# Adaptive mixing and quantised feed-forward layer on one Trainium2 core: another source for the mixing blocks of tiles 2 and 3, and another order of the first loads

## The chip, the cores and the metric

The kernel runs on one core of one Trainium2 chip. The metric is the device time of one execution in microseconds (us); of several runs the median is given. The time shown in a profile belongs to one execution of its own, recorded by the hardware profiler.

## The reference

The input x has 64 batches of 32 channels by 512 values. Each batch has a token between 0 and 15 that picks one of 16 mixing matrices of 32 by 32. The mixed rows then go through a gated feed-forward layer whose activations are quantised per row, and the result is added to x. The weights are whole numbers of at most 127 held in f32; cut to what matters:

```python
W = weights[condition]                                   # 64 matrices of 32x32
y = jnp.einsum('bct,bcd->bdt', x, W)                     # mix the channels of a batch
x_flat = y.reshape(-1, 512).astype(jnp.bfloat16)
qg, sg = _dynamic_quant(x_flat, inv_gate)                # round(xs / scale), scale = max|xs| / 127
qu, su = _dynamic_quant(x_flat, inv_up)
gate_out = (qg @ w_gate.T) * sg * s_wgate
up_out   = (qu @ w_up.T) * su * s_wup
inter = jnp.clip(jax.nn.silu(gate_out) * up_out, -10, 10).astype(jnp.bfloat16)
qi, si = _dynamic_quant(inter, inv_inter)
out = x + (qi @ w_down.T) * si * s_wdown
```

## The kernel before, in words

The 2048 rows are cut into 16 tiles of 128 rows, four batches to a tile. A tile passes through a pipeline of five engines, and each engine runs its own list of instructions in the order in which the program writes them; semaphores tie the lists together. For tile t:

- TensorE (PE) mixes: one product of the tile's x with a 128x128 matrix that has the four 32x32 blocks on its diagonal (`mix_all[:, t]`), into PSUM bank `y_ps` (`mix_in_batch`, L591). Two such banks alternate.
- ScalarE (ACT) copies y to bf16 (`y_out`, L269). GpSimd (POOL) multiplies it by the two smoothing vectors (`smooth`, L206, output `xs`). VectorE (DVE) takes the two row maxima (`amax_in`, L410), makes the scales (`scales`, L423) and their reciprocals (`reciprocals`, L428).
- ACT rounds both halves (`quantise`, L276, output `q`), PE transposes them (L597), ACT copies them out (`q_out`, L283), PE multiplies by the gate and up weights (`gate_up`, L613), DVE and ACT make the intermediate (L434, L288, L441), POOL clips and smooths it (`clip` L213, `smooth_mid` L222), DVE takes its maximum, POOL rounds it (`quantise_mid`, L229), PE transposes and multiplies by the down weights (L635, L650), DVE adds x (`down_out`, L448) and the SyncE queue (SP) stores.

An outer counter i runs on every engine and takes the stages of neighbouring tiles together; the lists near the start are written out by hand. Three things at the start matter here.

**The mixing blocks.** For tiles 0 to 3 (`EARLY = 4`) DVE makes row numbers out of tokens (L518), four gathers on POOL's own DMA queue fetch 128 rows of 32 values each (`gather_rows`, L234), and DVE and ACT copy the 32x32 pieces onto the diagonals (`place_upper` and `place_lower` for tiles 0 and 1; `place_pair`, L343, on ACT for tiles 2 and 3 together). For tiles 4 to 15 a fifth gather fetches the 64 whole matrices (`picked`, 64 rows of 4 KB, L244). SP writes them to `picked_dram` in DRAM (L175) and reads them back onto the diagonals with four transfers of small rows (L179). `mix_in_batch(4)` waits for these (`blocks_in`).

**The weights.** SP issues every large load in one row: x tiles 0 and 1; then, once `rows_in[0]` says that the first gather has landed, w_gate (L161), x2, w_up, x3, w_down, x4, x5; then the copy of `picked`. Gate and up weights are used as they come (the upper 16 bits of an f32 are the bf16). The down weights are multiplied by a scale and split into three bf16 parts: DVE does `fold(0)` on both halves (L456), which needs w_down, ACT copies each half out as the first part (`part_of_down`, L300), DVE subtracts (L461), and so on. In DVE's list `fold(0)` stands between the reciprocals of tile 0 and `amax_in(1)`. In ACT's list the two copies of the first part stand between `quantise(0)` and `y_out(2)`, those of the second between `quantise(1)` and `y_out(3)`.

**Keeping PE running.** Dummy products of an identity matrix (`keep_warm`, L562) fill PE's list at the start: 8 after the mix of tile 2, 8 after the two `folded` spreads, 16 after the transposes of tile 1.

The maxima of tiles 0 and 1 go to an SBUF buffer, `first_amax`; those of tiles 2 to 15 go to the first columns of the tile's own y bank in PSUM (`row_maxima`).

## Time and profile before

| | |
|---|---|
| median of 3 runs | 93.68 us (91.95 to 93.91) |
| the profiled execution, its own time | 88.77 us |
| its span, first to last instruction | 87.0 us |
| busy share of the span: PE, DVE, ACT, POOL | 81%, 79%, 72%, 74% |
| mean granted clock of PE | 0.976 |

The span starts with the first recorded instruction; all times of rows are counted from there. The profiled execution's own time is 1.8 us more than its span. It lies 4.9 us under the median of the three runs beside it, which carry no profile. In a row of the timeline the first number is the start in us, the second the time taken in us (of all instructions that the row merges), then engine, line and operation, and in brackets how long the engine had been idle and what ended that. SPq is the queue of SyncE, its number the time to issue a transfer and not to move the data.

### The profile page before, as it was taken

Reading aid. Unit: us, or ns where it says so; the run is one execution under the profiler, and the core shown is the slowest. Engines: PE = TensorE matmul, PEld = TensorE weight load, DVE = VectorE, ACT = ScalarE, POOL = GpSimd, SP = SyncE. Lnnn points to the kernel's source line nnn. Section 1 sums busy time; section 2 is a strip of 40 time slices with the busy share of each in tenths; the row PEclk is TensorE's granted clock in tenths of the full one; section 3 lists DMA queues with packets and bytes.
Section 4 is the critical chain, followed back from the end, with each engine's and each line's share of the span. In section 5 each row is a group of like instructions: output and inputs, shape, how many; then the busy total and the mean of one; then the engine's idle time right before and its main releaser. Section 6 shows DMA issues by size and latency. Waiting matters only on the chain.

```text
span 87.0 us, 1636 instructions
## 1 busy us (share of the span) xinstructions
PE 70.4 (81%) x493; PEld 44.3 (51%) x500; DVE 68.3 (79%) x140; ACT 63.0 (72%) x113; POOL 64.0 (74%) x76
## 2 busy tenths in 40 slices
PE   3979508992559599999999999999999795977550
PEld 3974505582246365665647566564756553633110
DVE  3614575967968797998999899899989998698730
ACT  4257339999369899898898989889898787531100
POOL 3577970457679999999999999999999955557200
PEclk9999998589999999999999999999999999999998
DMA  0817999423940431426165260320303023030453
GB/s 8 242 15 253 410 421 254 103 48 51 254 127 0 121 86 42 139 102 241 69 180 154 91 212 31 126 90 30 121 0 121 17 104 121 8 121 0 170 192 128
DMA packets 7225, 10.88 MB, mean 125 GB/s; under 512 B 2544, under 2 KB 2608, under 8 KB 7216
## 3 DMA queue, kind: packets, MB, share of 16 engines
q1 hardware_dynamic: 6864, 10.43, 36.5%
q0 software_dynamic: 208, 0.33, 1.5%
q8 instruction: 4, 0.07, 0.3%
q14 instruction: 5, 0.04, 0.2%
q10 hardware_dynamic: 144, 0.01, 0.1%
HBM read 6.31 MB, written 4.46 MB: 124 GB/s over the span
## 4 chain that ended last, share of the span: by engine, by line
POOL 42%; issue 27%; DMA 16%; PE 5%; SPq 3%; DVE 2%; ACT 1%; POOLq 1%
POOL xs L206 16%; DMA picked<-mix_w,tokens 8%; POOL clipped L213 8%; POOL qm L229 8%; POOL xm L222 6%; POOL rows L234 4%; DMA picked_dram<-picked 3%; SPq L179 3%; DMA mix_all<-picked_dram 2%; DMA tokens<-token 2%; PE y_ps L650 2%; PE y_ps L591 1%; PE gu_ps L613 1%; DVE res L448 1%; POOLq L42 1%
## 5 line engine op out<-in xcount | busy, mean ns | idle before, releaser
L206 POOL TENSOR_TENSOR xs<-y_bf,inv_in 128x1024 f32<-128x1024 bf16 x15 | 32.2, 2144 | 6.6 <-ACT y_bf L269 6.5
L591 PE MATMUL y_ps<-x_sb,mix_all 128*128 128x512 f32 x32 | 18.4, 658 | 8.3 <-issue 3.4
L276 ACT ACTIVATE q<-xs,rscale 128x512 f32<-128x512 f32 x32 | 21.3, 717 | 0.7 <-DVE rscale L428 0.3
L283 ACT ACTIVATE q_t<-qt_ps 128x1024 bf16<-128x1024 f16 x16 | 16.4, 1027 | 4.7 <-PE qt_ps L597 4.6
L650 PE MATMUL o_ps<-w_t,qm_t 128*128 128x512 bf16 x72 | 17.7, 379 | 0.8 <-ACT qm_t L295 0.5
L410 DVE TENSOR_REDUCE y_ps<-xs 128x2 f32<-128x1024 f32 x14 | 17.1, 1222 | 0.7 <-POOL xs L206 0.7
L613 PEld LDWEIGHTS gu_ps<-raw,q_t 128*128 128x128 bf16 x128 | 12.3, 97 | 9.8 <-issue 8.1
L613 PE MATMUL gu_ps<-raw,q_t 128*128 128x256 bf16 x128 | 17.2, 275 | 0.0
L222 POOL TENSOR_TENSOR xm<-clipped,inv_mid 128x256 f32<-128x256 bf16 x16 | 10.8, 674 | 1.4
L434 DVE TENSOR_TENSOR gu<-gu_ps,s_in 128x512 f32<-128x512 f32 x16 | 10.9, 683 | 0.7 <-PE gu_ps L613 0.7
L597 PE MATMUL qt_ps<-ident_f,q 128*128 128x128 f16 x128 | 10.2, 225 | 1.4 <-ACT q L276 1.4
L269 ACT ACTIVATE y_bf<-y_ps 128x512 bf16<-128x512 f32 x16 | 9.5, 592 | 1.6 <-PE y_ps L591 1.5
L229 POOL TENSOR_SCALAR qm<-xm,rscale 128x256 f32<-128x256 f32 x16 | 7.7, 482 | 3.9 <-DVE rscale L428 3.9
L650 PEld LDWEIGHTS o_ps<-w_t,qm_t 128*128 128x128 bf16 x78 | 7.0, 98 | 6.8 <-ACT qm_t L295 0.6
L441 DVE SCALAR_TENSOR_TENSOR inter<-gu,scale,gu_ps 128x256 bf16<-128x256 f32 x16 | 7.7, 480 | 3.2 <-ACT gu_ps L288 3.0
L591 PEld LDWEIGHTS y_ps<-x_sb,mix_all 128*128 128x128 f32 x32 | 5.0, 197 | 9.9 <-issue 9.3
L597 PEld LDWEIGHTS qt_ps<-ident_f,q 128*128 128x128 f16 x128 | 8.7, 101 | 2.4 <-ACT q L276 2.0
L448 DVE SCALAR_TENSOR_TENSOR res<-o_ps,scale,x_sb 128x512 f32<-128x512 f32 x13 | 9.7, 745 | 0.0
L295 ACT ACTIVATE qm_t<-qmt_ps 128x256 bf16<-128x256 f16 x16 | 5.9, 369 | 4.0 <-PE qmt_ps L635 4.0
L213 POOL TENSOR_SCALAR clipped<-inter 128x256 bf16<-128x256 bf16 x16 | 7.2, 452 | 2.1 <-DVE inter L441 0.8
L288 ACT ACTIVATE gu_ps<-gu,scale 128x256 f32<-128x256 f32 x16 | 7.6, 477 | 1.4 <-DVE gu L434 1.4
L234 POOL DMA_INDIRECT rows<-mix_w,row x4 | 4.0, 1002 | 2.3 <-DVE row L518 1.4
(61 smaller groups left out, 69.9 us busy)
## 6 DMA issues: line engine op xcount, KB each, us to landing
x_sb<-x SPq DMA_DIRECT2D x16, 256.0 KB, 2.7
out<-res SPq DMA_DIRECT2D x16, 256.0 KB, 2.0
raw<-w_gate SPq DMA_DIRECT2D x1, 512.0 KB, 3.6
raw<-w_up SPq DMA_DIRECT2D x1, 512.0 KB, 4.6
raw<-w_down SPq DMA_DIRECT2D x1, 512.0 KB, 6.5
picked_dram<-picked SPq DMA_DIRECT2D x1, 256.0 KB, 2.9
mix_all<-picked_dram SPq DMA_DIRECT2D x4, 48.0 KB, 2.3
rows<-mix_w,row POOLq DMA_INDIRECT x4, 3.4
```

What stands on the lines that cost most here:

```text
L206: nc.gpsimd.tensor_tensor(xs[t % N][:, :, :], y_bf[t % N][:, :].unsqueeze(1).to_broadcast([P, 2, T]), inv_in[:, :, :], ALU.mult).then_inc( ...
L213: nc.gpsimd.tensor_scalar(clipped[t % N][:, :], inter[t % N][:, :], LIMIT, -LIMIT, ALU.min, ALU.max).then_inc(clip_done, 1)
L222: nc.gpsimd.tensor_tensor(xm[t % N][:, :], clipped[t % N][:, :], inv_mid[:, :], ALU.mult).then_inc(xm_done, 1)
L229: nc.gpsimd.tensor_scalar(qm[t % N][:, :], xm[t % N][:, :], rscale[:, t + LAG, 2:3], ROUND_TO_F16, ALU.mult, ALU.add).then_inc(qm_done, 1)
L276: nc.scalar.activation(q[t % N][:, m, :], xs[t % N][:, m, :], ACT.Copy, bias=ROUND_TO_F16, scale=rscale[:, t, m:m + 1]).then_inc(q_done, 1)
L283: nc.scalar.activation(q_t[t % N][:, :, :, :], qt_ps[t % 2][:, :, :, :], ACT.Copy, bias=-float(OFFSET)).then_inc(qt_out, 1)
L410: nc.vector.tensor_reduce(row_maxima(t)[:, 0:2], xs[t % N][:, :, :], AX.X, ALU.max, apply_absolute_value=True).then_inc(amax_done, 1)
L434: nc.vector.tensor_tensor(gu[t % N][:, :, :], gu_ps[t % 2][:, :, :], s_in[:, :, :], ALU.mult).then_inc(gu_out, 1)
L591: nc.tensor.matmul(y_ps[t % 2][:, :], mix_all[:, t, :], x_sb[:, t * T:(t + 1) * T], start=True, stop=True).then_inc(y_done, 1)
L597: last = nc.tensor.transpose(qt_ps[bank][:, m, c, :], f16_low(q[p][:, m, c * P:(c + 1) * P]), ident_f16[:, :])
L613: last = nc.tensor.matmul(gu_ps[bank][:, m, :], q_t[p][:, m, c, :], w[m][:, c * I:(c + 1) * I], start=(j == 0 and c == 0), stop=(j == len( ...
L650: last = nc.tensor.matmul(bank[:, :], qm_t[p][:, c, :], w_t[j][:, 2, c * T:(c + 1) * T], start=(j == 0 and c == 0), stop=(j == PARTS - 1 a ...
```

## The change

Tile 2 no longer gets its blocks through a gather and ACT. SP reads the four tokens of tile 2 into a register (`value_load`; the token array gets 64 more columns for it) and issues four small transfers of 32x32 values straight from `mix_w` to the diagonal (`early_blocks`). They stand ahead of w_gate in SP's list, in place of the wait for `rows_in[0]`; they wait for the tokens and for the zeroing of `mix_all`. POOL gathers for tiles 0 and 1, then the 64 whole matrices, then for tile 3. ACT places tile 3 alone (`place_all`, four copies), and after `quantise(0)`. SP writes `picked_dram` right after x3 and ahead of x4, w_down and x5. The maxima of tile 0 and 1 go to two PSUM banks that are no longer needed, and `amax_in(1)` waits for ACT's fourth eviction. In the third step PE runs 28 dummy products in place of 8.

```diff
--- before.py
+++ after.py
@@ -26,6 +26,7 @@
     TC, IC = T // P, I // P
 
     EARLY = 4
+    GATHERED, BY_REGISTER = (0, 1, 3), (2,)
     WARM_UP = 14
     RES = 4
     AHEAD = 4
@@ -51,7 +52,7 @@
 
-        tokens = sb("tokens", [P, TILES + 1], I32)
+        tokens = sb("tokens", [P, TILES + 1 + B], I32)
         channel = sb("channel", [P, 1], I32)
         in_row = sb("in_row", [P, 1], I32)
         row = sb("row", [P, EARLY], I32)
@@ -112,13 +112,14 @@
 
         token_in, picked_in, picked_out = sem("token_in"), sem("picked_in"), sem("picked_out")
         cols_in, blocks_in = sem("cols_in"), sem("blocks_in")
-        rows_in = [sem(f"rows_in{t}") for t in range(EARLY)]
+        rows_in = {t: sem(f"rows_in{t}") for t in GATHERED}
+        early_in = {t: sem(f"early_in{t}") for t in BY_REGISTER}
         w_in = [sem(f"w_in{m}") for m in range(3)]
...
@@ -149,7 +150,7 @@
         @block.sync
         def _(sp):
             def load(t):
-                if t >= EARLY + AHEAD:
+                if t >= 2 * AHEAD:
                     sp.wait_ge(y_done, t - AHEAD + 1)
                 sp.dma_start(x_sb[:, t * T:(t + 1) * T], x_rows[t * P:(t + 1) * P, :]).then_inc(x_in[t], 16)
 
@@ -157,22 +158,32 @@
                 sp.wait_ge(res_done, t + 1)
                 sp.dma_start(out_rows[t * P:(t + 1) * P, :], res[t % RES][:, :]).then_inc(stored[t % RES], 16)
 
+            def early_blocks(t):
+
+                for j in range(PER):
+                    b = TILES + 1 + t * PER + j
+                    chosen = sp.value_load(tokens[0:1, b:b + 1], min_val=0, max_val=S - 1)
+                    sp.dma_start(mix_all[j * C:(j + 1) * C, t, j * C:(j + 1) * C],
+                                 mix_w[bass.ds(chosen, 1), :, :].rearrange("o c d -> (o c) d")).then_inc(early_in[t], 16)
+
             def load_weights(m, w):
                 sp.dma_start(raw[0][:, m, :], w).then_inc(w_in[m], 16)
 
             sp.dma_start(tokens[:, :], token).then_inc(token_in, 16)
             load(0)
             load(1)
-            sp.wait_ge(rows_in[0], 16)
+            sp.wait_ge(token_in, 16)
+            sp.wait_ge(mix_zero, 1)
+            early_blocks(2)
             load_weights(0, w_gate)
             load(2)
             load_weights(1, w_up)
             load(3)
-            load_weights(2, w_down)
-            load(4)
-            load(5)
             sp.wait_ge(picked_in, 16)
             sp.dma_start(picked_dram, picked[:, :]).then_inc(picked_out, 16)
+            load(4)
+            load_weights(2, w_down)
+            load(5)
             sp.wait_ge(picked_out, 16)
             sp.wait_ge(mix_zero, 2)
             for j in range(PER):
@@ -239,11 +250,12 @@
             diagonal(0, ident_f16)
             diagonal(1, ident_f32)
             pool.wait_ge(row_done, 1)
-            for t in range(EARLY):
-                gather_rows(t)
+            gather_rows(0)
+            gather_rows(1)
             pool.indirect_dma_start(picked[:, :], None, mix_w.rearrange("s c d -> s (c d)"),
                                     bass.IndirectOffsetOnAxis(ap=tokens[0:B, TILES:TILES + 1].bitcast(mybir.dt.uint32), axis=0)
                                     ).then_inc(picked_in, 16)
+            gather_rows(3)
             for i in range(TILES + 5):
                 if exists(i - 4):
                     smooth_mid(i - 4)
@@ -335,13 +347,12 @@
                     nc.scalar.activation(mix_all[j * C:(j + 1) * C, t, j * C:(j + 1) * C],
                                          rows[j * C:(j + 1) * C, t, :], ACT.Copy).then_inc(placed_lower, 1)
 
-            def place_pair():
-
-                for t in range(2, EARLY):
-                    act.wait_ge(rows_in[t], 16)
+            def place_all(t):
+
+                act.wait_ge(rows_in[t], 16)
                 for j in range(PER):
-                    nc.scalar.activation(mix_all[j * C:(j + 1) * C, 2:EARLY, j * C:(j + 1) * C],
-                                         rows[j * C:(j + 1) * C, 2:EARLY, :], ACT.Copy).then_inc(placed_pair, 1)
+                    nc.scalar.activation(mix_all[j * C:(j + 1) * C, t, j * C:(j + 1) * C],
+                                         rows[j * C:(j + 1) * C, t, :], ACT.Copy).then_inc(placed_all, 1)
 
             act.dma_start(cols[:, :], columns).then_inc(cols_in, 16)
             act.preload_act_table(ACT.Silu)
@@ -358,13 +369,14 @@
                     spread_to_sbuf(2, s_in[:, :, :].rearrange("p a b -> p (a b)"), s_in_ps)
                 if i == 1:
                     spread_to_sbuf(3, inv_mid[:, :], inv_mid_ps[:, 0:I])
-                    place_pair()
                 if exists(i - 2):
                     q_out(i - 2)
                 if exists(i - 3):
                     gate_silu(i - 3)
                 if exists(i - 1):
                     quantise(i - 1)
+                if i == 1:
+                    place_all(3)
                 if i in (1, 2):
                     for c in range(IC):
                         part_of_down(i - 1, c)
@@ -394,7 +406,7 @@
             def row_maxima(s):
 
                 if s < 2:
-                    return first_amax[:, s, :]
+                    return (inv_gate_ps, inv_mid_ps)[s][:, 0:3]
                 return y_ps[s % 2][:, 0:3] if s < TILES else last_amax[:, s - TILES, :]
 
             def amax_in(t):
@@ -406,6 +418,8 @@
                     nc.vector.tensor_reduce(row_maxima(0)[:, 1:2], xs[0][:, 1, :], AX.X, ALU.max,
                                             apply_absolute_value=True).then_inc(amax_done, 1)
                 else:
+                    if t == 1:
+                        dve.wait_ge(spread_evicted, 4)
                     dve.wait_ge(xs_done, t + 1)
                     nc.vector.tensor_reduce(row_maxima(t)[:, 0:2], xs[t % N][:, :, :], AX.X, ALU.max,
                                             apply_absolute_value=True).then_inc(amax_done, 1)
@@ -580,8 +594,10 @@
                 if t < 2:
                     pe.wait_ge(placed_upper, PER // 2 * (t + 1))
                     pe.wait_ge(placed_lower, PER // 2 * (t + 1))
-                elif t == 2:
-                    pe.wait_ge(placed_pair, PER)
+                elif t in BY_REGISTER:
+                    pe.wait_ge(early_in[t], 16 * PER)
+                elif t == 3:
+                    pe.wait_ge(placed_all, PER)
                 elif t == EARLY:
                     pe.wait_ge(blocks_in, 16 * PER)
                 if t >= 4:
@@ -694,7 +710,7 @@
                     for c in range(IC):
                         spread(2 * TC + 3 * IC, TC, folded[c])
                 if i in (2, 3):
-                    keep_warm(8, gu_ps[1][:, 0, :])
+                    keep_warm(8 if i == 2 else 28, gu_ps[1][:, 0, :])
                 if exists(i - 4):
                     gate_up(i - 4)
                 if exists(i - 3):
@@ -730,7 +746,7 @@
     arrays = {
         "x": x,
         "token": np.concatenate([np.repeat(token.reshape(-1, per).T, C, axis=0),
-                                 np.resize(token, P).reshape(P, 1)], axis=1),
+                                 np.resize(token, P).reshape(P, 1), np.tile(token, (P, 1))], axis=1),
         "mix_w": mix_w,
         "w_gate": transposed(inputs["L0_ffn_w_gate"]),
         "w_up": transposed(inputs["L0_ffn_w_up"]),
```

On SP's queue, between the first loads of x and the blocks of tiles 4 to 15, this stands in the kernel before (L161 loads weights, L154 tiles of x, L175 writes `picked_dram`, L179 reads it back):

```order
L163 DMA tokens<-token 128x17
L154 DMA x_sb<-x 128x512 x2
L161 DMA raw<-w_gate 128x1024
L154 DMA x_sb<-x 128x512
L161 DMA raw<-w_up 128x1024
L154 DMA x_sb<-x 128x512
L161 DMA raw<-w_down 128x1024
L154 DMA x_sb<-x 128x512 x2
L175 DMA picked_dram<-picked 64x1024
L179 DMA mix_all<-picked_dram 32x12x32 x4
```

and this in the changed one (the first block of the four is shown; L165 is the register load, L166 the small transfer, L170 the weights, L155 the tiles of x, L183 the write of `picked_dram`):

```order
L155 DMA x_sb<-x 128x512 x2
L165 TENSOR_LOAD tokens
L165 ISA x2
L166 ISA
L166 DMA mix_all<-mix_w 32x32
...
L170 DMA raw<-w_gate 128x1024
L155 DMA x_sb<-x 128x512
L170 DMA raw<-w_up 128x1024
L155 DMA x_sb<-x 128x512
L183 DMA picked_dram<-picked 64x1024
L155 DMA x_sb<-x 128x512
L170 DMA raw<-w_down 128x1024
```

Four register loads, twelve register instructions and four transfers now stand ahead of w_gate, and the write of `picked_dram` and one tile of x now stand ahead of w_down.

On ACT, from the first y copies to that of tile 2, in the kernel before (L269 copies y, L343 places tiles 2 and 3, L276 rounds, L300 makes the first part of the down weights):

```order
L269 ACTIVATE y_bf<-y_ps 128x512
L261 ACTIVATE inv_mid<-qt_ps 128x256
L343 ACTIVATE mix_all<-rows 32x2x32 x4
L276 ACTIVATE q<-xs,rscale 128x512 x2
L300 ACTIVATE w_t<-o_ps 128x512
L300 ACTIVATE w_t<-qmt_ps 128x512
```

and in the changed one (L354 places tile 3 alone, L312 makes the first part of the down weights):

```order
L281 ACTIVATE y_bf<-y_ps 128x512
L273 ACTIVATE inv_mid<-qt_ps 128x256
L288 ACTIVATE q<-xs,rscale 128x512 x2
L354 ACTIVATE mix_all<-rows 32x32 x4
L312 ACTIVATE w_t<-o_ps 128x512
L312 ACTIVATE w_t<-qmt_ps 128x512
```

The rounding of tile 0 has passed the placing; the two copies of the down weights still stand ahead of the next copy of y.

## Rows read from the trace of the kernel before

**Rows 1.** The page, part 1: busy us, share of the span, instructions

```profile
PE 70.4 (81%) x493; PEld 44.3 (51%) x500; DVE 68.3 (79%) x140; ACT 63.0 (72%) x113; POOL 64.0 (74%) x76
```

**Rows 2.** Timeline, POOL: start us, us, instruction, idle before and releaser

```profile
8.24 0.90 POOL L244 DMA_INDIRECT picked<-mix_w,tokens  x1 [0.30 <-issue]
...
10.28 2.14 POOL L206 TENSOR_TENSOR xs<-y_bf,inv_in 128x1024 f32<-128x1024 bf16 x1
...
16.43 2.15 POOL L206 TENSOR_TENSOR xs<-y_bf,inv_in 128x1024 f32<-128x1024 bf16 x1 [4.01 <-ACT y_bf L269]
...
20.02 2.14 POOL L206 TENSOR_TENSOR xs<-y_bf,inv_in 128x1024 f32<-128x1024 bf16 x1 [1.45 <-ACT y_bf L269]
...
22.80 0.67 POOL L222 TENSOR_TENSOR xm<-clipped,inv_mid 128x256 f32<-128x256 bf16 x1
...
24.52 2.14 POOL L206 TENSOR_TENSOR xs<-y_bf,inv_in 128x1024 f32<-128x1024 bf16 x1 [1.05 <-ACT y_bf L269]
...
32.20 2.15 POOL L206 TENSOR_TENSOR xs<-y_bf,inv_in 128x1024 f32<-128x1024 bf16 x1
```

**Rows 3.** Timeline, DVE, ACT and PE from 11 to 24 us, some rows

```profile
11.09 1.36 DVE L423 TENSOR_SCALAR scale<-first_amax 128x2 f32<-128x2 f32 x1
...
12.20 1.09 ACT L343 ACTIVATE mix_all<-rows 32x64 f32<-32x64 f32 x4 [2.64 <-DMA rows<-mix_w,row]
...
13.32 1.33 ACT L276 ACTIVATE q<-xs,rscale 128x512 f32<-128x512 f32 x2
...
13.94 0.70 DVE L456 TENSOR_TENSOR o_ps<-raw,o_ps 128x512 f32<-128x512 f32 x1 [1.28 <-DMA raw<-w_down]
...
14.67 0.60 ACT L300 ACTIVATE w_t<-o_ps 128x512 bf16<-128x512 f32 x1
...
15.76 0.59 ACT L269 ACTIVATE y_bf<-y_ps 128x512 bf16<-128x512 f32 x1
...
20.34 0.15 DVE L423 TENSOR_SCALAR scale<-y_ps 128x2 f32<-128x2 f32 x1
...
22.71 1.10 PE L591 MATMUL y_ps<-x_sb,mix_all 128*128 128x512 f32 x2 [2.51 <-DMA mix_all<-picked_dram]
...
23.85 0.60 ACT L269 ACTIVATE y_bf<-y_ps 128x512 bf16<-128x512 f32 x1 [1.38 <-PE y_ps L591]
```

**Rows 4.** Timeline, SP's queue: start us, us to issue

```profile
5.62 0.33 SPq L161 DMA_DIRECT2D raw<-w_gate  x1
...
5.99 0.43 SPq L154 DMA_DIRECT2D x_sb<-x  x1
...
7.41 0.51 SPq L161 DMA_DIRECT2D raw<-w_down  x1
...
15.25 0.49 SPq L175 DMA_DIRECT2D picked_dram<-picked  x1
...
18.18 2.81 SPq L179 DMA_DIRECT2D mix_all<-picked_dram  x4
```

**Rows 5.** DMA issues: count, KB each, us from issue to landing (x_sb: issued 5.99)

```profile
tokens<-token SPq DMA_DIRECT2D x1, 8.5 KB, 1.8
...
raw<-w_gate SPq DMA_DIRECT2D x1, 512.0 KB, 3.6
...
x_sb<-x SPq DMA_DIRECT2D x1, 256.0 KB, 3.8
...
raw<-w_down SPq DMA_DIRECT2D x1, 512.0 KB, 6.5
...
picked_dram<-picked SPq DMA_DIRECT2D x1, 256.0 KB, 2.9
...
picked<-mix_w,tokens POOLq DMA_INDIRECT x1, 7.0
```

**Rows 6.** Busy us by engine in 16 to 18 us, PE clock, DMA share, GB/s

```profile
16.00:18.00 2.00, 2.00 (x6) 0.71 (x5) 1.89 (x5) 2.00 (x4) 1.57 (x1) 0.54 0.60 131
```

**Rows 7.** Line L708, the load of the flag into a register of PE, ns

```profile
L708 PEldq TENSOR_LOAD <-flag x1: 484/484/484, 84.6 to 84.6; - x1
```

More of the change, by code:

```diff
@@ L73, in adaln_ffn @@
         x_sb = sb("x_sb", [P, TILES * T], F32)
-        first_amax = sb("first_amax", [P, 2, 3], F32)
         last_amax = sb("last_amax", [P, LAG, 3], F32)
@@ L120, in adaln_ffn @@
         channel_done, in_row_done, row_done = sem("channel_done"), sem("in_row_done"), sem("row_done")
-        placed_upper, placed_lower, placed_pair = sem("placed_upper"), sem("placed_lower"), sem("placed_pair")
+        placed_upper, placed_lower, placed_all = sem("placed_upper"), sem("placed_lower"), sem("placed_all")
         spread_done, spread_evicted = sem("spread_done"), sem("spread_evicted")
```

## The prediction

> **What bounds the kernel now.** I read the busy shares first, then the chain of work that ended last, then the timeline of POOL, and last the rows in which POOL waits. The shares alone say little: PE is at 81% and three more engines are near 75% [rows 1]. The timeline says more. From tile 4 on POOL gets through one tile in (32.20 − 24.52) / 2 = 3.84 us and shows no idle time ahead of the smoothing of tile 6 [rows 2]. POOL's work per tile is not touched by the change, so the end of the kernel moves by as much as the smoothing of tile 4 moves, which starts at 24.52. Everything is decided before that.
>
> POOL has three waits in the head, 4.01, 1.45 and 1.05 us, all ended by ACT's copy of y [rows 2]. What holds that copy back differs.
>
> *Tile 2, the 4.01 us.* ACT copies y of tile 2 at 15.76, and before it in its list come the placing (12.20 to 13.29), the rounding of tile 0 (13.32 to 14.65) and the two copies of the down weights from 14.67 on [rows 3]. Those copies wait for DVE's fold, which starts at 13.94 after a wait for w_down [rows 3], issued at 7.41 [rows 4] and 6.5 us under way [rows 5], so landed at 13.91. Two things are thus late together: ACT is free at 14.65, and w_down allows its first copy at 13.94 + 0.70 = 14.64.
>
> *Tile 3, the 1.45 us.* ACT simply works without a gap from the copies on. It follows rigidly from them.
>
> *Tile 4, the 1.05 us.* Its mix waits 2.51 us for the blocks read back from DRAM and starts at 22.71; ACT then waits 1.38 us for it [rows 3]. Without this wait POOL could start when `xm` of tile 0 is done, 22.80 + 0.67 = 23.47 [rows 2], plus 0.05. PE could start the mix once the scale of tile 2 frees the bank at 20.34 + 0.15 [rows 3]. So at most 1.0 us is to be had from the blocks.
>
> **The change part by part.** I call L the moment at which w_down lands, now 13.91. POOL's tile 2 starts at L + 2.5, tile 4 at L + 10.6, or at L + 9.6 without the wait for the blocks.
>
> *Wait for the blocks.* The gather of the 64 matrices is issued at 8.24 and takes 0.90 us of issue and 0.30 us of gap [rows 2]; with two gathers fewer ahead it goes out 2 × 1.2 = 2.4 us earlier, at 5.8. It now lands after 7.0 us [rows 5], among the weights. At worst it again takes 7.0 us and lands at 12.8. The path from there to the mix of tile 4 takes 22.71 − 15.25 = 7.5 us now [rows 3, 4], which gives 20.3 at the latest. PE can't take that mix before L + 6.6, over 20.4 for any L of today or later. The wait is gone: −1.0 us relative to L. What is late next is POOL itself.
>
> *Start of the weights.* Now w_gate is issued at 5.62 [rows 4], when the first gather is in. In the changed kernel SP starts on the blocks of tile 2 when the tokens are in, 0.74 + 1.8 = 2.54 [rows 5], and has four times a register load, three register instructions and a small transfer to issue. No row shows this on SP. The nearest load into a register takes 0.48 us on PE [rows 7]; an issue takes 0.33 to 0.51 us [rows 4], and the four small-row transfers take 2.81 us together, 0.70 each. From below a block is 0.48 + 0.33 = 0.81 us and w_gate goes out at 5.8, from above 0.48 + 0.70 with the register work at as much again as the load, 1.66 us, and it goes out at 9.2. I take 0.48 + 0.47 + 0.15 = 1.1 us, nearest to the plain rows, so 2.54 + 4.4 = 6.95: +1.3 us for L, from +0.2 to +3.6. The Trainium skill (DMA: Bandwidth & Descriptors, Latency and other measured facts) gives a floor of about 600 ns for a tensor_load; this trace's 484 ns on PE is under it, and by the page the sum would be an estimated 0.5 us longer.
>
> *Order of the queue.* Ahead of w_down now stand the write of `picked_dram` and x4. When that write runs alone, in 16 to 18 us, the DMA engines are 0.60 busy, 1.2 us of all 16 [rows 6]. x4 is 256 KB like x2, which lands 9.79 − 9.22 = 0.6 us after w_gate [rows 4, 5]. If the queue keeps its order both are paid in full: +1.8 us. Against that, the gather no longer competes with w_down. From w_gate's landing to w_down's pass 4.7 us for 1536 KB, where 0.57 us per 256 KB would be 3.4; so up to 1.3 us was lost to others. The early gather may fall in the pause before w_gate, so I credit 0.4 us, from 0 to 1.3.
>
> Together L moves by 1.3 + 1.8 − 0.4 = +2.7 us, to 16.6. From below: 0.2 + 1.8 − 1.3 = +0.7. From above: 3.6 + 1.8 = +5.4. There is a check from another side: if the gather lands only at 12.8, SP issues write, x4 and w_down by 13.8, and with w_gate's 3.6 us to landing L is 17.4.
>
> *Placing and rounding on ACT.* Tile 2's placing goes, tile 3's (four short copies, by 1.09 us at most) moves behind the rounding of tile 0. *First maxima in PSUM.* The scale of tile 0 takes 1.36 us from 11.09 on and ends at 12.45, when POOL's pass from 10.28 ends at 12.42; with a PSUM source the same takes 0.15 us [rows 2, 3]. So the rounding of tile 0 can start near 11.5 in place of 13.32, end near 12.9, and the placing near 14.0. All this ends before L + 0.7 = 17.3, when ACT makes its first copy of the down weights. I cost it at nothing: the cover is the wait for w_down. If that cover is gone it is worth 14.65 − 14.0, some 0.7 us.
>
> *Mix of tile 2, 28 dummy products.* x2 goes out behind w_gate at about 7.3 and, at 3.8 us, lands near 11.1; the mix and 28 products end by about 14.5, and the transposes of tile 0 by about 15.2. ACT takes them only after the first copies, at L + 2.3. Nothing is gained and nothing lost. After that PE has no work until ACT is there, so its clock may fall for a while later than now; between nothing and 0.5 us, and I take nothing.
>
> **Sum.** −1.0 + 2.7 = +1.7 us. The profiled execution would take 88.77 + 1.7 = 90.5 us, and with the same offset the median 93.68 + 1.7 = 95.4 us. The 4.9 us between the profiled execution and the median are unexplained and are the main reason for a broad range.
>
> **The rivals.**
>
> *w_down lands in time.* If its landing hardly moves, because four blocks cost little and the queue doesn't keep its order across engines, the wait for the blocks is a clean gain: 93.68 − 1.0 = 92.7. If it landed before 13.3 the cover would be gone too, and 0.7 us more would come from ACT: 92.0. For it: the gather leaves the busiest stretch. Against it: 512 KB more stand ahead of w_down. The Trainium skill (SBUF — State Buffer, Who interferes with whom) says that a tensor_scalar in a two-port mode and a GpSimd instruction block each other for their whole length. The trace agrees at one place, 1.36 us against 0.15; the head would have to be bound by this scale for the rule to give the time of this rival.
>
> *The copy through DRAM is what is long in runs without a profile.* If much of the 4.9 us lies between the gather and the blocks, the wait for them is longer there than 2.51 us, and the earlier gather gives back 2.4 us and more: about 93.68 − 3 = 90.7. Nothing in the profile speaks for it.
>
> *SP is the bound: slower by much.* The mechanism is the four register blocks. At 1.66 us each w_gate leaves 3.6 us later, L moves by 5.4 at most and, with the credit, 5.0: 93.68 + 5.0 − 1.0 = 97.7. It decides from 1.3 us a block on. For it: one issue of small rows is dear, 2.81 us for four. Against: those have far more rows.
>
> *No effect.* If L moves by 1.0 the two terms cancel, 93.7. This is the lower part of my own case.
>
> **How the numbers follow.** My case, L later by 0.7 to 4 us, 0.52; w_down in time 0.25 (92.0 to 92.7); the long copy 0.08; dear blocks 0.15. The predicted time is 95.4. Two per cent, about what a measurement of this kernel can tell from no change, are 1.9 us, so the bounds are 91.8 and 95.6. Of my case a little under half is above 95.6. Slower is 0.24 + 0.15 = 0.39, faster 0.08 and a part of the case in time, 0.15 together, and 0.46 remain for no difference. The range reaches from 92.0, the end of the case in time, to 97.7, the dear blocks.
>
> **What would show it.** Right: in the changed profile SP issues w_gate near 7.0 and w_down after `picked_dram`; w_down lands between 16 and 17.5; DVE's first fold waits for it longer than 1.28 us; POOL's wait before tile 2 grows to over 6 us, and the mix of tile 4 waits for the scale of tile 2 and not for a DMA; the first scale takes 0.15 us; POOL's rate stays 3.84 us. Wrong: w_down lands before 15, or tile 4's smoothing starts before 24.5, or POOL shows new waits after tile 5.

## The result, and the profile after

Ten runs of each kernel give a median of 92.55 us (91.89 to 93.92) for the changed kernel and 91.59 us (89.50 to 93.91) for the kernel before. The ratio is 1.026 (95% interval 1.019 to 1.034): the change makes the kernel slower, and whether by more than 2% is not settled. The ratio is taken over those runs that lie near each kernel's fastest; the medians stand 1.0% apart. The profiled execution of the changed kernel takes 92.97 us and its span is 91.0 us, against 88.77 and 87.0.

The timeline of POOL in the changed kernel, the smoothing of tiles 1 to 6, the rounding of tile 1's intermediate (33.53) and the clip of tile 2 (34.78):

```profile
9.64 2.13 POOL L217 TENSOR_TENSOR xs<-y_bf,inv_in 128x1024 f32<-128x1024 bf16 x1
...
19.69 2.14 POOL L217 TENSOR_TENSOR xs<-y_bf,inv_in 128x1024 f32<-128x1024 bf16 x1 [7.92 <-ACT y_bf L281]
...
23.42 2.14 POOL L217 TENSOR_TENSOR xs<-y_bf,inv_in 128x1024 f32<-128x1024 bf16 x1 [1.59 <-ACT y_bf L281]
...
26.83 2.13 POOL L217 TENSOR_TENSOR xs<-y_bf,inv_in 128x1024 f32<-128x1024 bf16 x1
...
30.89 2.13 POOL L217 TENSOR_TENSOR xs<-y_bf,inv_in 128x1024 f32<-128x1024 bf16 x1 [0.20 <-ACT y_bf L281]
...
33.53 0.48 POOL L240 TENSOR_SCALAR qm<-xm,rscale 128x256 f32<-128x256 f32 x1 [0.51 <-DVE rscale L442]
...
34.78 0.40 POOL L224 TENSOR_SCALAR clipped<-inter 128x256 bf16<-128x256 bf16 x1 [0.77 <-DVE inter L455]
...
36.26 2.14 POOL L217 TENSOR_TENSOR xs<-y_bf,inv_in 128x1024 f32<-128x1024 bf16 x1 [0.32 <-ACT y_bf L281]
```

POOL's wait before tile 2 has grown from 4.01 to 7.92 us, the 1.05 us before tile 4 is gone, and tile 4 starts at 26.83 in place of 24.52 [rows 2]. Four short waits have come after it, 0.20 us for y, 0.51 us for a reciprocal, 0.77 us for `inter` and 0.32 us for y, 1.8 us together: tile 6 follows tile 4 after 9.43 us where it was 7.68. From tile 6 to the end of the span it is 91.0 − 36.26 = 54.7 us, and was 87.0 − 32.20 = 54.8. So 2.3 us were lost ahead of tile 4 and 1.7 us between tile 4 and tile 6, and nothing later.

The timeline of all engines, the rows that answer to [rows 3, 4] (L470 is the first fold, L354 the placing of tile 3, L312 the copies of the down weights, L576 the dummy products):

```profile
7.47 0.42 SPq L170 DMA_DIRECT2D raw<-w_gate  x1
...
10.38 0.16 DVE L437 TENSOR_SCALAR scale<-gu_ps 128x2 f32<-128x2 f32 x1
...
10.90 0.88 SPq L170 DMA_DIRECT2D raw<-w_down  x1
...
12.02 0.96 ACT L354 ACTIVATE mix_all<-rows 32x32 f32<-32x32 f32 x4
...
12.28 1.96 PE L607 MATMUL y_ps<-x_sb,mix_all 128*128 128x512 f32 x2 [2.03 <-DMA x_sb<-x]
...
14.03 2.60 PE L576 MATMUL gu_ps<-ident_f 128*128 128x128 f16 x28
...
17.20 0.69 DVE L470 TENSOR_TENSOR o_ps<-raw,o_ps 128x512 f32<-128x512 f32 x1 [6.46 <-DMA raw<-w_down]
...
17.93 0.60 ACT L312 ACTIVATE w_t<-o_ps 128x512 bf16<-128x512 f32 x1 [4.95 <-DVE o_ps L470]
...
23.90 1.10 PE L607 MATMUL y_ps<-x_sb,mix_all 128*128 128x512 f32 x2 [0.43 <-DVE scale L437]
...
28.81 1.37 PE L607 MATMUL y_ps<-x_sb,mix_all 128*128 128x512 f32 x2 [2.26 <-DVE scale L437]
```

The fold waits 6.46 us for w_down, which has landed at 17.2, and ACT, done with its placing at 12.98, waits 4.95 us for the fold. The scale of tile 0 takes 0.16 us. The mix of tile 4 waits for DVE's scale, no more for a DMA. The mix of tile 5 waits 2.26 us for the next scale. In the kernel before it waited 1.03 us for it:

```profile
26.19 1.10 PE L591 MATMUL y_ps<-x_sb,mix_all 128*128 128x512 f32 x2 [1.03 <-DVE scale L423]
```

The four small transfers on SP's queue (their issue, with the register loads between them), and the DMA issues of the page with the time to landing, which answer to [rows 5]:

```profile
3.79 3.63 SPq L166 DMA_DIRECT2D mix_all<-mix_w  x4
```

```profile
raw<-w_down SPq DMA_DIRECT2D x1, 512.0 KB, 6.3
...
picked_dram<-picked SPq DMA_DIRECT2D x1, 256.0 KB, 5.6
...
tokens<-token SPq DMA_DIRECT2D x1, 40.5 KB, 2.1
...
picked<-mix_w,tokens POOLq DMA_INDIRECT x1, 3.7
```

The gather of the 64 matrices lands 3.7 us after its issue at 6.02, so at 9.7, and 5.5 us before its old time. Its copy then takes 5.6 us where it was 2.9, among the loads.

The windows of 20 to 29 and 29 to 33 us (busy us and instructions of each engine, PE's granted clock, DMA share, GB/s):

```profile
20.00:29.00 9.00, 5.39 (x51) 3.78 (x52) 7.46 (x16) 7.92 (x14) 7.16 (x6) 1.00 0.16 59
...
29.00:33.00 4.00, 3.96 (x20) 2.34 (x19) 2.41 (x4) 2.04 (x4) 3.64 (x4) 0.57 0.27 66
```

PE's clock is 1.00 and then 0.57 on average: for 3.4 of these 4 us it was granted 1.2 GHz of 2.4. Such a stretch is called a dip below. Just before, PE had been idle from 26.55 to 28.81.

### The profile page after: what moved, and what is told of

It is laid out like the page before. It is cut to its first block, busy times and chain, and to the rows that moved or that the text cites. A ratio compares the mean times of both kernels' runs of the same rounds, so it can differ in the third digit from the quotient of the medians.

```text
span 91.0 us, 1702 instructions
## 1 busy us (share of the span) xinstructions
PE 74.5 (82%) x513; PEld 46.7 (51%) x520; DVE 66.9 (74%) x140; ACT 63.1 (69%) x113; POOL 63.1 (69%) x75
## 4 chain that ended last, share of the span: by engine, by line
POOL 32%; issue 27%; DMA 13%; ACT 10%; PE 6%; DVE 6%; SPq 1%; POOLq 1%; DVEq 0%; ACTq 0%
POOL xs L217 12%; DMA raw<-w_down 7%; POOL qm L240 7%; POOL clipped L224 7%; POOL xm L233 4%; DMA picked<-mix_w,tokens 4%; ACT w_t L312 2%; DMA tokens<-token 2%; POOL rows L245 2%; ACT q L288 2%; PE gu_ps L629 2%; ACT q_t L295 2%; PE y_ps L666 2%; ACT y_bf L281 2%; PE y_ps L607 2%
## 5 line engine op out<-in xcount | busy, mean ns | idle before, releaser
L217 POOL TENSOR_TENSOR xs<-y_bf,inv_in 128x1024 f32<-128x1024 bf16 x15 | 32.1, 2141 | 10.1 <-ACT y_bf L281 10.0
L629 PE MATMUL gu_ps<-raw,q_t 128*128 128x256 bf16 x128 | 18.0, 283 | 2.7 <-ACT q_t L295 2.7
L629 PEld LDWEIGHTS gu_ps<-raw,q_t 128*128 128x128 bf16 x128 | 12.5, 99 | 12.6 <-issue 10.1
L300 ACT ACTIVATE gu_ps<-gu,scale 128x256 f32<-128x256 f32 x16 | 7.6, 475 | 1.9 <-DVE gu L448 1.9
L470 DVE TENSOR_TENSOR o_ps<-raw,o_ps 128x512 f32<-128x512 f32 x1 | 0.7, 695 | 6.5 <-DMA raw<-w_down 6.5
```

What stands on the lines that cost most here:

```text
L217: nc.gpsimd.tensor_tensor(xs[t % N][:, :, :], y_bf[t % N][:, :].unsqueeze(1).to_broadcast([P, 2, T]), inv_in[:, :, :], ALU.mult).then_inc( ...
L629: last = nc.tensor.matmul(gu_ps[bank][:, m, :], q_t[p][:, m, c, :], w[m][:, c * I:(c + 1) * I], start=(j == 0 and c == 0), stop=(j == len( ...
```

## The experiments

Each line gives, from the profile of the run, when the first fold starts (L, the landing of w_down where it is waited for), when POOL starts the smoothing of tiles 2, 4 and 6, and the span, in us; then the median of all its runs, that of the kernel before measured beside it, and the ratio of the two, taken like the ratio above. k_down_leads has no ratio: one of its six runs took 87.52 us and the five others 90.52 to 92.42.

| kernel | L | tile 2 | tile 4 | tile 6 | span | median | before | ratio |
|---|---|---|---|---|---|---|---|---|
| before | 13.94 | 16.43 | 24.52 | 32.20 | 87.0 | 91.59 | | |
| changed | 17.20 | 19.69 | 26.83 | 36.26 | 91.0 | 92.55 | 91.59 | 1.026 |
| a_down_ahead | 17.07 | 19.57 | 26.87 | 35.98 | 90.8 | 91.63 | 91.49 | 1.022 |
| b_blocks_last | 16.81 | 22.49 | 32.45 | 42.03 | 96.8 | 99.17 | 91.49 | 1.111 |
| c_both | 14.55 | 18.18 | 27.35 | 37.45 | 92.3 | 94.70 | 91.49 | 1.067 |
| g_warm | 18.29 | 20.78 | 27.93 | 35.87 | 90.7 | 92.31 | 91.49 | 1.041 |
| k_down_leads | 12.12 | 15.28 | 24.75 | 33.66 | 88.4 | 91.12 | 91.98 | |
| h_before_down_first | no wait | 15.92 | 24.30 | 32.05 | 86.8 | 89.39 | 91.98 | 0.981 |
| e_psum_maxima | 14.02 | 16.51 | 25.68 | 33.36 | 88.1 | 90.09 | 91.98 | 0.989 |
| j_8_products | 18.53 | 21.02 | 28.31 | 36.30 | 91.0 | 92.27 | 91.98 | 1.020 |
| n_k8 | 11.68 | 15.17 | 23.81 | 31.50 | 86.3 | 88.20 | 90.02 | 0.978 |
| n_k8_warm | 12.25 | 15.17 | 24.97 | 33.31 | 88.1 | 88.59 | 90.02 | 0.988 |
| p_no_registers | no wait | 15.63 | 23.69 | 33.14 | 87.9 | 90.72 | 90.02 | 1.014 |
| q_before_warm | 13.81 | 16.30 | 24.59 | 32.28 | 87.0 | 88.89 | 90.02 | 0.994 |

In every line the span is that of tile 6 plus 54.7 to 54.9 us. In the changed kernel, a, g and j, which have the register blocks first and the late w_down, tile 4 starts 9.6 to 9.8 us after L, for L from 17.07 to 18.53.

From tile 4 to tile 6 the lines fall in two groups. In six of them (changed, a, b, c, k, p) PE waits 2.26 us ahead of the mix of tile 5, a dip begins within 1.3 us of that mix's start, and tile 6 follows tile 4 after 8.9 to 10.1 us. In the other eight that wait is 0.36 to 1.39 us, there is no dip there, and it is 7.7 to 8.3 us.

**a_down_ahead.**

```diff
+            load_weights(2, w_down)
             sp.wait_ge(picked_in, 16)
             sp.dma_start(picked_dram, picked[:, :]).then_inc(picked_out, 16)
             load(4)
-            load_weights(2, w_down)
             load(5)
```

> The changed kernel with one edit: w_down is issued right behind x3, ahead of the wait for the gather and of the write of picked_dram and x4. Theory (the landing of w_down, L, sets the head): the 1.2 us of the write and the 0.6 us of x4 go from L, 17.2 becomes about 15.4, and the smoothing of tile 4 on POOL starts at L + 9.6 = 25.0 instead of 26.8; 1.8 us faster than the changed kernel, about +0.6 us against the kernel before. The mix of tile 4 still waits for the scale of tile 2 and not for a DMA. Rival (the order of the queue costs nothing, the late start of w_gate does it all): L stays near 17. Rival (the copy must stand early or the blocks are late): the mix of tile 4 waits over 1 us for a DMA.

The issue of w_down, the mix of tile 2 and the first fold in its timeline:

```profile
9.18 0.53 SPq L170 DMA_DIRECT2D raw<-w_down  x1
...
13.60 2.08 PE L607 MATMUL y_ps<-x_sb,mix_all 128*128 128x512 f32 x2 [3.59 <-DMA x_sb<-x]
...
17.07 0.70 DVE L470 TENSOR_TENSOR o_ps<-raw,o_ps 128x512 f32<-128x512 f32 x1 [6.40 <-DMA raw<-w_down]
```

w_down was issued 1.7 us earlier than in the changed kernel and landed at the same time: the size that was expected was missed in the profiled run. In that run x2 came late too (PE waits 3.59 us for it, against 2.03), so the DMAs were slower before w_down was reached. The median, 91.63, is 0.9 us under the changed kernel's, but was measured at another time; against the kernel before the ratio is 1.022 (1.011 to 1.034), near the changed kernel's. That the order on the queue is worth 1.8 us is not shown.

**b_blocks_last and c_both.** In b the blocks stand behind x5; in c w_down stands behind x3 and the blocks behind it. In both w_gate waits for the first gather.

```diff
-            sp.wait_ge(token_in, 16)
-            sp.wait_ge(mix_zero, 1)
-            early_blocks(2)
+            sp.wait_ge(rows_in[0], 16)
             load_weights(0, w_gate)
...
+            early_blocks(2)
```

> The changed kernel with one edit: the four register blocks of tile 2 stand behind x5 on SP's queue and w_gate waits for the first gather as in the kernel before. Theory (the four blocks cost 1.8 us of start): w_gate is issued near 5.9 instead of 7.5 and L moves from 17.2 to about 15.6, unless the gather of the 64 matrices, now among the weights again, lands after 9.7 and holds w_down back on SP: then L is about 17 and only the reason has changed. The rival that the blocks cost nothing says that L stays at 17.2 with the gather landing at 9.7.

> Both edits: w_gate waits for the first gather as before, w_down directly behind x3, then the register blocks, then the copy, x4 and x5. Theory: w_down lands where it does in the kernel before, near 14, tile 4's smoothing starts at L + 9.6 = 23.6, about 0.9 us before that of the kernel before (24.5), and the time is 0.9 us under the kernel before. Rival (the clock or something after tile 5 does the damage): the smoothing of tile 4 starts earlier and the time is not under the kernel before.

The mix of tile 2 in b, and the mix of tile 2 and the first transposes in c:

```profile
19.73 2.04 PE L608 MATMUL y_ps<-x_sb,mix_all 128*128 128x512 f32 x2 [9.12 <-issue]
```

```profile
15.43 2.04 PE L608 MATMUL y_ps<-x_sb,mix_all 128*128 128x512 f32 x2 [5.52 <-issue]
...
19.38 0.61 PE L614 MATMUL qt_ps<-ident_f,q 128*128 128x128 f16 x8
```

The gather of 64 matrices took 5.5 us again in both and held w_down back on SP in b, as the expectation had it. But both are slower than the kernel before, with ratios of 1.111 (1.092 to 1.130) and 1.067 (1.059 to 1.075), by a thing that I had not weighed: four blocks take 3.6 us of SP's time from the issue of the first transfer to the end of the last wherever they stand, and 4.6 us with the first register load, and the mix of tile 2 waits for the last of them. In c, L is 14.55, near that of the kernel before, and tile 4 still starts 2.8 us later than there: the mix of tile 2 runs at 15.43, behind it come 28 dummy products, part of them in a dip, and the transposes of tile 0, which need neither, start at 19.38. Neither of the two later places on this queue is cheap for the blocks.

**g_warm.**

```diff
                 if i == 4:
                     keep_warm(16, gu_ps[1][:, 0, :])
+                if i == 5:
+                    keep_warm(34, inv_mid_ps)
```

> The changed kernel with 34 dummy products of PE ahead of the mix of tile 5, in the 2.3 us in which PE waits for the scale of tile 3. In the profile of the changed kernel the granted clock falls to half from 29.5 to 32.9 and POOL's tiles 5 and 6 take 1.7 us more than two tiles do later. Theory (this dip is a second cost beside w_down): the dip goes, POOL's smoothing of tile 4 stays near 26.8 and that of tile 6 starts 7.7 us after it, not 9.4; 1.7 us faster than the changed kernel. Rival (the dip comes from an earlier pause, or is hidden): no change in the time, or the dip only moves.

The window of 29 to 33 us, and POOL's smoothing of tile 6:

```profile
29.00:33.00 4.00, 3.10 (x30) 2.07 (x27) 3.36 (x8) 2.90 (x5) 3.73 (x5) 1.00 0.16 61
```

```profile
35.87 2.15 POOL L217 TENSOR_TENSOR xs<-y_bf,inv_in 128x1024 f32<-128x1024 bf16 x1
```

The clock stays up and tile 6 follows tile 4 after 7.94 us instead of 9.43. By the profiles the dip thus cost 1.5 us. In the span it shows little, since w_down happened to land 1.1 us later in this run (18.29), with the same list of loads; that is the scatter of the DMAs from run to run. The timing does not show the 1.7 us that were expected: the median is 92.31 against the changed kernel's 92.55, measured at another time, and the ratio to the kernel before is 1.041 (1.030 to 1.052).

**j_8_products.** The changed kernel with `keep_warm(8, ...)` in both steps.

> The changed kernel with 8 dummy products behind the mix of tile 2 instead of 28. Theory (they are covered): they run while ACT waits for w_down, so POOL's smoothing of tiles 2 to 4 keeps its distance of 2.5, 6.2 and 9.6 us from the landing of w_down; the time is within 1 us of the changed kernel, and the clock has at least as many dips. Rival (the 28 products put the transposes of tile 0 on the path): 0.5 us or more faster at the same landing of w_down.

The first transposes, the first fold, the smoothing of tile 4 and the mix of tile 5:

```profile
14.91 1.06 PE L613 MATMUL qt_ps<-ident_f,q 128*128 128x128 f16 x8
...
18.53 0.69 DVE L470 TENSOR_TENSOR o_ps<-raw,o_ps 128x512 f32<-128x512 f32 x1 [7.71 <-DMA raw<-w_down]
...
28.31 2.14 POOL L217 TENSOR_TENSOR xs<-y_bf,inv_in 128x1024 f32<-128x1024 bf16 x1
...
30.34 1.10 PE L607 MATMUL y_ps<-x_sb,mix_all 128*128 128x512 f32 x2 [1.39 <-DVE scale L437]
```

The transposes run 1.6 us earlier than with 28 products and nobody takes them earlier. Tile 4 starts at L + 9.78. Up to there the products were covered. Tile 6, though, starts at L + 17.8, and at L + 19.1 in the changed kernel: the second dip of j stands earlier, from 20.0 to 26.7, the mix of tile 4 starts at 26.23, 7.7 us after L instead of 6.7, and that of tile 5 waits 1.39 us and has no dip behind it. Whether the fewer products brought this about one profile can't tell; the ratio, 1.020 (1.015 to 1.024), stands beside the changed kernel's 1.026.

**k_down_leads, n_k8, n_k8_warm.** The order of the loads in all three; n_k8 has 8 products in both steps, n_k8_warm 36 and 8, and g_warm's 34.

```diff
             early_blocks(2)
-            load_weights(0, w_gate)
+            load_weights(2, w_down)
             load(2)
-            load_weights(1, w_up)
             load(3)
             sp.wait_ge(picked_in, 16)
             sp.dma_start(picked_dram, picked[:, :]).then_inc(picked_out, 16)
+            load_weights(0, w_gate)
+            load_weights(1, w_up)
             load(4)
-            load_weights(2, w_down)
             load(5)
```

> The changed kernel with the large loads in another order: w_down takes the place of w_gate right behind the register blocks, then x2, x3, the copy, w_gate, w_up, x4, x5. Theory (the landing of w_down sets the head of the changed kernel): issued near 7.3 and first in its queue it lands after 4.2 us, near 11.5; the fold no longer waits longer than ACT does, ACT makes its first copy of the down weights when tile 3 is placed, near 13.1, the smoothing of tile 2 starts near 15 instead of 19.7 and that of tile 4 near 22 instead of 26.8, over 3 us faster than the changed kernel and about 1 to 2 us under the kernel before. What may be late next: w_up, wanted by the gate product of tile 0 near 16, or the blocks for tile 4, wanted near 19. Rival (the late start of SP's loads and the clock's dips are the loss): under 1 us faster than the changed kernel.

> The order of loads that has w_down lead (k_down_leads), with 8 dummy products behind the mix of tile 2 in place of 28. In k_down_leads the first transposes start at 16.3, behind the mix of tile 2 (12.83) and the 28 products (2.74 us), ACT waits 2.2 us for them, and POOL's tile 3 starts at 21.3 instead of 15.3 + 3.6. Theory (with w_down early the 28 products are on the path): the transposes start near 15, tile 3's smoothing near 19.5 and tile 4's near 23, 1.5 us under k_down_leads. Rival (the products are covered, as they are in the changed kernel): no change.

> n_k8 with 28 more dummy products ahead of the mix of tile 2, where PE waits for x2, and 34 ahead of the mix of tile 5. Theory (the dips of the clock are a cost of their own, 1.7 us in the changed kernel): no dip before the end, tile 6 follows tile 4 after 7.7 us, and the runs lie closer together, at the low end of n_k8; some 1 us under its median. Rival (dummy products only delay): not faster than n_k8.

The fold, the 28 products, ACT's copy of the first transposes and POOL's tiles 2 and 3 in k_down_leads:

```profile
12.12 0.70 DVE L470 TENSOR_TENSOR o_ps<-raw,o_ps 128x512 f32<-128x512 f32 x1 [0.75 <-DMA raw<-w_down]
...
13.79 2.74 PE L576 MATMUL gu_ps<-ident_f 128*128 128x128 f16 x28
...
15.28 2.14 POOL L217 TENSOR_TENSOR xs<-y_bf,inv_in 128x1024 f32<-128x1024 bf16 x1 [3.00 <-ACT y_bf L281]
...
17.42 1.02 ACT L295 ACTIVATE q_t<-qt_ps 128x1024 bf16<-128x1024 f16 x1 [2.21 <-PE qt_ps L613]
...
21.34 2.15 POOL L217 TENSOR_TENSOR xs<-y_bf,inv_in 128x1024 f32<-128x1024 bf16 x1 [3.91 <-ACT y_bf L281]
```

and in n_k8 the fold, the same copy, the gate product of tile 0, POOL's tiles 3 and 4 and the mix of tile 4:

```profile
11.68 0.70 DVE L470 TENSOR_TENSOR o_ps<-raw,o_ps 128x512 f32<-128x512 f32 x1 [0.42 <-DMA raw<-w_down]
...
16.00 1.02 ACT L295 ACTIVATE q_t<-qt_ps 128x1024 bf16<-128x1024 f16 x1 [0.90 <-PE qt_ps L613]
...
18.30 1.07 PE L629 MATMUL gu_ps<-raw,q_t 128*128 128x256 bf16 x8 [0.60 <-DMA raw<-w_up]
...
19.91 2.14 POOL L217 TENSOR_TENSOR xs<-y_bf,inv_in 128x1024 f32<-128x1024 bf16 x1 [2.60 <-ACT y_bf L281]
...
22.00 1.10 PE L607 MATMUL y_ps<-x_sb,mix_all 128*128 128x512 f32 x2 [1.29 <-issue]
...
23.81 2.14 POOL L217 TENSOR_TENSOR xs<-y_bf,inv_in 128x1024 f32<-128x1024 bf16 x1 [0.44 <-ACT y_bf L281]
```

With w_down first its wait shrinks from 6.46 us to 0.75 and tile 2 starts 4.4 us earlier than in the changed kernel, but in k_down_leads tile 4 only 2.1 us earlier: ACT waits 2.21 us for the transposes behind the 28 products. The expected gain over the changed kernel, over 3 us, is missed: the span is 2.6 us shorter and the median 1.4 us. With 8 products this wait is 0.90 us, tile 3 starts 1.4 us earlier and tile 4 0.9 us. The same 20 products that cost nothing up to tile 4 in j cost that much here, since w_down no longer covers them. Tile 4 gains less than tile 3 because its mix now waits until 22.00, 1.8 us past the scale of tile 2; the blocks from DRAM, issued from 14.34 on, took 4.8 to 6.1 us to land, among w_gate and w_up, so it is most likely they that it waits for. The rest of the 2.1 us between the spans is the dip after tile 4, which n_k8 does not have. n_k8 is 2.2% under the kernel before, ratio 0.978 (0.967 to 0.988), the lowest of all versions, though the interval overlaps that of h_before_down_first. n_k8_warm is 0.988 (0.979 to 0.997). The 1 us that it was to gain on n_k8 is missed: its median is 0.4 us above n_k8's, and in its profile w_up came late and PE waited, with a dip behind it:

```profile
19.02 1.87 PE L629 MATMUL gu_ps<-raw,q_t 128*128 128x256 bf16 x8 [2.75 <-DMA raw<-w_up]
```

**h_before_down_first.** The kernel before, w_down in w_gate's place, then x2, w_gate, x3, w_up.

> The kernel before with w_down and w_gate exchanged, w_up after x3; nothing else. Theory: w_down lands near 9.2 instead of 13.9 and the fold's wait goes, but ACT is held by placing tiles 2 and 3 until 13.3 and by the rounding until 14.65, and the mix of tile 4 waits for the blocks from DRAM as before. The smoothing of tile 4 stays at 24.5 within 0.5 us: no difference. This tells that in the kernel before w_down and the blocks were late together, so that neither part alone was worth anything. Rival (w_down alone bounds both kernels): 1 us or more faster than the kernel before.

The placing and the smoothing of tile 4:

```profile
11.94 1.09 ACT L343 ACTIVATE mix_all<-rows 32x64 f32<-32x64 f32 x4 [2.55 <-DMA rows<-mix_w,row]
...
24.30 2.14 POOL L206 TENSOR_TENSOR xs<-y_bf,inv_in 128x1024 f32<-128x1024 bf16 x1
```

The fold's wait is gone and tile 4 starts at 24.30, 0.2 us earlier: in the profile it is as expected. The timing is not: 0.981 (0.976 to 0.986). But the runs of the kernel before beside h were long ones (the fastest took 90.22, beside the other kernels 88.57 to 89.5), and e came out under it too. How much of the 1.9% is h's own stays open. A cause that I can't exclude is that in runs in which w_down lands late the kernel before pays for it and h does not.

**e_psum_maxima.** Of the change only the maxima, with the wait that `amax_in(1)` gets for them, in the kernel before.

```diff
                 if s < 2:
-                    return first_amax[:, s, :]
+                    return (inv_gate_ps, inv_mid_ps)[s][:, 0:3]
```

> The kernel before with one part of the change: the maxima of tiles 0 and 1 in PSUM. The scale of tile 0 takes 0.15 us instead of 1.36 and ends near 11.3. Theory: the rounding of tile 0 still stands behind the placing on ACT, which ends at 13.3, so nothing else moves, within 0.3 us. Rival (the lock between DVE and POOL cost the head 1.2 us): about 1 us faster.

The scale of tile 0, the placing and the rounding:

```profile
10.93 0.16 DVE L424 TENSOR_SCALAR scale<-gu_ps 128x2 f32<-128x2 f32 x1
...
11.97 1.09 ACT L342 ACTIVATE mix_all<-rows 32x64 f32<-32x64 f32 x4 [2.69 <-DMA rows<-mix_w,row]
...
13.08 1.33 ACT L275 ACTIVATE q<-xs,rscale 128x512 f32<-128x512 f32 x2
```

The scale takes 0.16 us for 1.36 and the rounding still starts behind the placing, at 13.08. In this run the gather landed later (15.67), and so tile 4 did. The ratio is 0.989 (0.981 to 0.997), with the reservation of h: no gain is seen in the profile.

**p_no_registers.** The kernel before with the order of loads of k, the gather of 64 third, the placing of tiles 2 and 3 behind the rounding, and e's edit.

> The kernel before with w_down first, the gather of the 64 matrices third and its copy right behind x3, the maxima in PSUM, and the placing of tiles 2 and 3 behind the rounding of tile 0: all of the change but the register blocks, and the order mended. w_gate and w_up stand behind the copy. Theory (the register blocks are pure cost, 1.8 us of SP): w_down is issued near 5.4 and lands near 9, tile 4's smoothing starts before that of n_k8, near 22.5. Rival (the blocks by register are what makes tile 2 early): tile 2's mix waits for the placing until past 14 and the time is above n_k8.

The mixes of tile 2 and tile 5:

```profile
13.82 1.10 PE L595 MATMUL y_ps<-x_sb,mix_all 128*128 128x512 f32 x2 [4.01 <-issue]
...
25.68 2.05 PE L595 MATMUL y_ps<-x_sb,mix_all 128*128 128x512 f32 x2 [2.26 <-DVE scale L427]
```

Missed: w_down was early enough for no wait, but tile 2's mix waits for the placing until 13.82, tile 4 starts at 23.69 and not 22.5, and a dip of the clock behind a wait of 2.26 us costs 1.8 us between tiles 4 and 6. Ratio 1.014 (1.006 to 1.022). What the register blocks are worth once w_down leads is not shown. n_k8 has them and its ratio is lower, but its tile 2 starts only 0.5 us earlier than here and its tile 4 0.1 us later; the 1.6 us between the two at tile 6 come after tile 4, where p has a dip and n_k8 has none.

**q_before_warm.** The kernel before with 48 products for the 8 ahead of the mix of tile 2 and 40 for 16 ahead of that of tile 4.

> The kernel before with 40 more dummy products ahead of the mix of tile 2 and 24 more ahead of the mix of tile 4, where PE waits anyway. Theory (the runs of the kernel before that take 2 to 6 us more than its fastest are those in which PE's clock falls once or twice in the head): the spread narrows to the low end and the median is 1 us or more under the kernel before. Rival (the spread comes from the DMAs): no change of median and spread.

The windows of 5 to 20 and 20 to 33 us:

```profile
5.00:20.00 15.00, 12.52 (x137) 9.37 (x136) 9.82 (x18) 11.04 (x25) 8.61 (x8) 1.00 0.71 217
...
20.00:33.00 13.00, 9.48 (x83) 6.48 (x82) 10.39 (x22) 10.24 (x17) 11.15 (x12) 1.00 0.42 114
```

No dip. The 17 runs of the kernel before beside q lie between 88.85 and 92.62 us (median 90.02), with mean clocks of 0.94 to 1.00; those of q lie between 88.21 and 90.69 (median 88.89), all but one at 0.998 or more. The ratio is 0.994 (0.989 to 0.9985). So the dips are a part of what spreads the kernel before, and not all of it: the runs of q still spread over 2.5 us with hardly a dip, and among the runs of the kernel before with a mean clock of 0.956 to 0.962 the time goes from 88.86 to 92.62. What the rest is these runs don't show; the landings of the DMAs, which scatter by over 1 us, are the nearest candidate.

## Why the prediction was right, step by step

*The number.* The changed kernel was expected at 95.4 us and took 92.55, near the lower end of the range of 92.0 to 97.7. The largest part of the gap is the starting point: 93.68 us was the median of three runs, and that of ten is 91.59. From there +1.7 us would give 93.3, and the medians moved by +1.0. By the number alone, 92.55 fits the rival of w_down in time (92.0 to 92.7), which the profile refutes. So the mechanism came out and the number was in part lucky. The chances gave 0.39 to slower and 0.46 to no difference, parted at two per cent, and the interval of the ratio holds the two per cent.

*What bounds.* Right: the span is the start of tile 6 plus 54.7 to 54.9 us in all 14 kernels, and the fixed distance from L to tile 4 held over 1.5 us of scatter (changed, a, g, j). The prediction had put the fixed point at tile 4, and between tiles 4 and 6 up to 2.4 us were still to be lost (c_both).

*Wait for the blocks, −1.0 us.* Right: tile 4 starts at L + 9.6 instead of L + 10.6, and the mix waits for the scale.

*Start of the weights, +1.3 us.* It was 7.47 − 5.62 = 1.85. A block costs (7.47 − 2.83) / 4 = 1.16 us, for the 1.1 estimated; the rest is the token transfer, 40.5 KB instead of 8.5, which lands 2.1 us after its issue instead of 1.8, so that the blocks start at 2.83 and not at 2.54. That transfer was left out of the sum.

*Order of the queue, +1.8 − 0.4 us.* From the issue of w_gate to the fold it was 8.3 us and is 9.7: +1.4, as summed. That it agrees so well is luck: in g and j, with the same list of loads, it is 11.0 and 11.1 us, +2.7 and +2.8. The direction is right, the size lies within the scatter of the landings, and the split is not shown, since a_down_ahead, which takes the 1.8 us away, landed w_down no earlier in its profile.

*Placing, rounding, maxima, 28 products, at nothing.* Right up to tile 4 as long as something covers them: w_down covers the products (j), and in the kernel before the placing covers the faster scale (e). The cover can be seen to go in k and n_k8, where the 20 products cost 1.4 us at tile 3 and 0.9 us at tile 4.

*The clock, at nothing.* This is the term that was mis-sized. The prediction looked for a dip while ACT waits for w_down and bounded it by 0.5 us. It had named new waits of POOL after tile 5 as a sign of being wrong, and they came: 0.51, 0.77 and 0.32 us ahead of tile 6. The dip behind them came later than expected, when the mix of tile 5 waited, and cost 1.5 to 1.7 us (g_warm, and the two groups under the table). It follows from a gain: the mix of tile 4 starts 6.7 us after L instead of 8.8, that of tile 5 is held by the scale of tile 3, which comes 11.3 us after L and came 12.0, and PE stands still between them. This last step is read from the rows; j, where the mix of tile 4 came late again and no dip followed, fits it. In the profiles the loss is thus 4.0 us: 2.3 where 1.7 was forecast (−1.0 + 1.85 + 1.4), and 1.7 of the clock.

*From profile to median.* The forecast of +1.7 us, 1.8%, lies between the 1.0% of the medians and the 2.6% of the ratio. Of the 4.9 us that were unexplained 2.1 are the median of three runs, as said above. The other 2.8 lie between the median and a profile that is one of the fastest executions of its kernel; dips are a part of them, as q_before_warm shows, and the rest is open. That the medians moved by less than the profiles is likely for the same reason, since the usual runs of the kernel before have dips and late landings too; no run shows it.

*The rivals.* A w_down in time is refuted by the 6.46 us of the fold's wait. The long copy would have made the kernel faster, and it came out slower. Dear blocks, from 1.3 us a block on, are refuted by 1.16.

## What to carry to other kernels

When two things arrive together, removing the wait for one is worth only the distance to the other: order a queue of loads by who is waited for first, and here, in the profiles, that was the weight that two copies in the middle of ScalarE's list needed, not the one that the program uses first. Filler and moved work cost nothing only while a named wait covers them, so they must be measured again after each change to that wait. An engine that gets its work earlier than the next step can take it stands idle for longer, and on TensorE that idle time can be paid twice: here the 2.26 us of waiting were followed by a dip worth 1.5 to 1.7 us.

## What the runs showed of the hardware that was not expected

- The same list of loads landed w_down at 17.20, 18.29 and 18.53 us in three executions (changed, g, j). Its issue moved by 0.4 us between them and its way from issue to landing from 6.3 to 7.2 us.
- A load into a register on SP with its transfer comes to 1.16 us, of which the load itself is 0.26 to 0.46 us. The transfer of 4 KB lands 1.6 us after its issue ahead of the weights (changed), and 4.2 us behind them (c_both).
- A small DVE operation from SBUF, 1.36 us beside a pass of POOL, takes 0.16 us from PSUM in each kernel that has the maxima there. From the same SBUF buffer it takes 0.17 us at 16.39 in the kernel before, when POOL is idle. The Trainium skill (SBUF — State Buffer, Who interferes with whom) states the lock between the two engines, and the rows agree.
